# Adding weighted expert rows into a running sum in DRAM instead of keeping a table per token and choice

**Profile.** The page is one execution under the profiler, slowest core; times in us unless marked ns, Lnnn a source line. Parts: engine busy times, 40 slices in busy tenths (PEclk is TensorE's granted clock), DMA queues, the critical chain, the costliest instruction groups (busy, mean ns, idle before and its releaser), DMA issues.

```text
span 1823.7 us, 32206 instructions
## 1 busy us (share of the span) xinstructions
PE 1512.1 (83%) x10208; PEld 1088.7 (60%) x10208; DVE 1134.5 (62%) x2759; ACT 776.7 (43%) x1634; POOL 653.5 (36%) x621
## 2 busy tenths in 40 slices
PE   2347999999955789889997999989963999999991
PEld 2336888888954235435543544444433988888881
DVE  5553445554536888879986888778533455554555
ACT  1112444444412156655574556556642444444430
POOL 1463445555533204401341135030033354445541
PEclk9999999999986599999998999999985999999996
DMA  9923222222021321222122312121013222222226
GB/s 316 286 93 130 90 89 91 92 91 91 23 93 60 104 83 45 90 65 63 54 80 59 84 53 87 56 83 53 3 46 111 75 92 90 91 89 92 92 78 228
DMA packets 127904, 168.25 MB, mean 92 GB/s; under 512 B 15557, under 2 KB 112399, under 8 KB 126720
## 3 DMA queue, kind: packets, MB, share of 16 engines
q1 hardware_dynamic: 111344, 130.52, 23.0%
q0 software_dynamic: 12288, 32.14, 5.2%
q10 hardware_dynamic: 4160, 4.19, 0.6%
HBM read 100.70 MB, written 67.60 MB: 92 GB/s over the span
## 4 chain that ended last, share of the span: by engine, by line
PE 44%; DVE 11%; issue 4%; DMA 3%; ACT 2%; SPq 2%; POOL 1%; POOLq 0%; DVEq 0%; ACTq 0%
PE bank L488 9%; PE bank L475 9%; PE bank L971 6%; PE bank L884 6%; PE bank L943 5%; DVE MX L896 4%; PE bank L703 4%; SPq L812 2%; DMA GF<-token_out 1%; DVE BST L261 1%; PE bank L946 1%; PE bank L287 1%; ACT PR L956 1%; PE bank L887 1%; DVE XN L273 1%
## 5 line engine op out<-in xcount | busy, mean ns | idle before, releaser
L956 ACT ACTIVATE PR<-bank 128x512 f32<-128x512 f32 (+3 forms) x768 | 351.7, 491 | 236.1 <-PE bank L946 183.3
L896 DVE TENSOR_REDUCE MX<-bank 128x1 f32<-128x512 f32 (+3 forms) x768 | 384.5, 551 | 99.0 <-PE bank L887 54.2
L556 DVE CAST HH<-GE 128x512 fp32r<-128x512 f32 x256 | 139.0, 543 | 350.1 <-ACT GE L519 349.3
L488 PE MATMUL bank<-W2H,HH 128*128 128x256 f32 x1024 | 287.6, 281 | 11.2 <-DVE HL L558 11.2
L884 PE MATMUL bank<-STK,STQ 96*128 96x512 bf16 (+3 forms) x768 | 260.1, 349 | 43.7 <-DVE MX L896 28.9
L519 ACT ACTIVATE GE<-bank 128x512 f32<-128x512 f32 x256 | 151.9, 598 | 325.8 <-PE bank L475 311.1
L488 PE MATMUL bank<-W2H,HL 128*128 128x256 f32 x1024 | 285.4, 279 | 0.0
L488 PE MATMUL bank<-W2L,HH 128*128 128x256 f32 x1024 | 285.3, 279 | 0.0
L943 PE MATMUL bank<-STQ,STK 99*128 99x512 bf16 (+3 forms) x768 | 255.2, 337 | 16.2 <-ACT PR L956 10.2
L633 POOL DMA_INDIRECT token_out<-YS,GOAL x128 | 130.3, 1018 | 345.9 <-ACT YS L533 313.4
L884 PEld LDWEIGHTS bank<-STK,STQ 96*128 96x128 bf16 x768 | 76.9, 100 | 223.0 <-DVE MX L896 161.8
(11 more groups left out here) (140 smaller groups left out, 2348.0 us busy)
## 6 DMA issues: line engine op xcount, KB each, us to landing
WRAW<-in_L_ffn_w_dram SPq DMA_DIRECT2D x32, 1024.0 KB, 8.4
XR<-expert_rows SPq DMA_DIRECT2D x32, 514.0 KB, 4.2
qk_parts<-PT SPq DMA_DIRECT2D x32, 384.0 KB, 2.7
STQ<-qk_parts SPq DMA_DIRECT2D x192, 64.0 KB, 2.2
STK<-qk_parts SPq DMA_DIRECT2D x192, 64.0 KB, 2.2
expert_rows<-G SPq DMA_DIRECT2D x16, 514.0 KB, 10.3
token_out<-G SPq DMA_DIRECT2D x8, 1024.0 KB, 20.2
G<-token_out SPq DMA_DIRECT2D x8, 1024.0 KB, 5.5
```

The lines of the kernel that those rows point to most:

```text
L488: ins = nc.tensor.matmul(o, h[:, f % 4, rows], w[:, f, :], start=(f == 0 and t % 2 == 0 and i == 0), stop=(f == NF - 1 and i == 2), skip_g ...
L556: nc.vector.tensor_copy(HH[:, f % 4, :], GE[:, f % 2, :]).then_inc(s["h_hi"], 1)
L896: nc.vector.tensor_reduce(MX[:, c, h * TPB + q:h * TPB + q + 1], MAXB[n % 3][:, 0:cols], AX.X, ALU.max).then_inc(at["mx_red"], 1)
L956: nc.scalar.activation(PR[:, n % (2 * GH), 0:cols], STB[n % 2][:, 0:cols], ACT.Exp, scale=SCORE_SCALE).then_inc(at["exp"], 1)
```

**Old kernel.**

- time, median of 3 runs: 1830.02 us (1822.68 to 1830.41)
- profiled execution, span of the trace: 1823.7 us (no device time beside the span is given for it)
- TensorE matmul busy: 1512.1 us (83%)
- VectorE busy: 1134.5 us (62%)
- ScalarE busy: 776.7 us (43%)
- GpSimd busy: 653.5 us (36%)
- HBM read / written: 100.70 MB / 67.60 MB

**Task.**

```python
def moe(x):                                   # 4096 tokens, 8 experts, top 2, capacity 512
    scores = softmax(xf @ router_w)
    weights, experts = top_k(scores, 2)
    out = zeros_like(xf)
    for k in range(2):
        # per expert: the first 512 tokens that chose it, gelu(xe @ w1) @ w2, rows back to their tokens
        y = dispatch_compute(xf, experts[:, k], w1, w2, 512)
        out = out + y * weights[:, k][:, None]
    return out + bias

x = x + 0.5 * moe(layernorm(x))
x = x + attention(layernorm(x))
x = x + 0.5 * moe(layernorm(x))
```

**Change tried.**

`token_out` goes. Each phase has a running sum in DRAM (`token_sum0`, `token_sum1`) of 4096 rows and 512 spare rows. It starts as X with half the bias: GpSimd adds the bias a batch at a time (`start_pool`), and SyncE stores the batch (`start_sync`). A token's two weights travel with its row as two more columns, so `expert_rows` is 259 wide instead of 257. ScalarE multiplies by the weight as it copies from PSUM, in four pieces instead of two, and GpSimd's four indirect DMAs per block add into the sum; a row over capacity or empty goes to a spare row. After phase 0 X is loaded back from the sum. In phase 1 the last block is not scattered with addition: its rows of the sum are gathered to LASTR, the whole sum is copied DRAM to DRAM to the output, VectorE adds the weighted PSUM rows to LASTR, and these rows are scattered over the output. The filling of `token_out` with zeros at the start is gone, and the index that the routing scatter waits for is now announced after the weights are computed.

```diff
-        yt = nc.dram_tensor("token_out", [TOPK * TOK, D], F32, kind="Internal").ap()
+        acc = [nc.dram_tensor(f"token_sum{n}", [TOK + CAP, D], F32, kind="Internal").ap() for n in range(2)]
...
-            nc.vector.tensor_scalar(slt[:, :], flat, float(SLOTS), None, ALU.add).then_inc(s["route"], 1)
+            nc.vector.tensor_scalar(slt[:, :], flat, float(SLOTS), None, ALU.add)
...
             for c in range(TOPK):
-                ins = nc.vector.tensor_tensor(WV_[:, c, :], EW[:, c, :], RS[:, :], ALU.mult)
-            k.add(ins)
-            k.sync()
-            nc.vector.scalar_tensor_tensor(WP[:, bass.ds(b, 1), :].rearrange("p o n -> p (o n)"),
-                                           WV_[:, :, :].rearrange("p k t -> p (k t)"), 0.5,
-                                           OK[:, :, :].rearrange("p k t -> p (k t)"), ALU.mult, ALU.mult)
+                ins = nc.vector.scalar_tensor_tensor(xn[:, :, D + 1 + c], EW[:, c, :], 0.5, RS[:, :], ALU.mult, ALU.mult)
+            ins.then_inc(s["route"], 1)
...
             for k in range(TOPK):
                 sp.wait_ge(rt[ph][f"scattered{k}"], SCATTERED * NB)
                 row_sync(sp, s, 0, k)
+            for b in range(NB) if ph == 0 else (NB - 1,):
+                start_sync(sp, ph, b)
             with sp.Fori(0, NE - 1) as e:
...
-            for i in range(2):
-                nc.scalar.activation(YS[k][:, 2 * i:2 * i + 2, :], Y[i][:, :].rearrange("p (t n) -> p t n", t=2),
-                                     ACT.Copy).then_inc(s["y_evac"], 1)
+            for t in range(NS):
+                ins = nc.scalar.activation(YS[k][:, t, :], Y[t // 2][:, (t % 2) * D:(t % 2 + 1) * D], ACT.Copy,
+                                           scale=WS[:, k, t:t + 1])
+                if t % 2 == 1:
+                    ins.then_inc(s["y_evac"], 1)
...
             for t in range(NS):
                 nc.gpsimd.indirect_dma_start(
-                    out=yt[:, :], out_offset=bass.IndirectOffsetOnAxis(ap=GOAL[:, k, t:t + 1], axis=0),
-                    in_=YS[k][:, t, :], in_offset=None, bounds_check=SLOTS - 1, oob_is_err=False,
+                    out=acc[ph][:, :], out_offset=bass.IndirectOffsetOnAxis(ap=GOAL[:, k, t:t + 1], axis=0),
+                    in_=YS[k][:, t, :], in_offset=None, bounds_check=TOK + CAP - 1, oob_is_err=True, compute_op=ALU.add,
                 ).then_inc(s[f"y_out{k}"], 16)
+
+        def last_dve(dve):
+            s, k = ff[1], TOPK - 1
+            dve.wait_ge(s["down"], 4 + 2 * NF * NE)
+            dve.wait_ge(last["rows"], 16 * NS)
+            for t in range(NS):
+                nc.vector.scalar_tensor_tensor(LASTR[:, t, :], Y[t // 2][:, (t % 2) * D:(t % 2 + 1) * D], WS[:, k, t:t + 1],
+                                               LASTR[:, t, :], ALU.mult, ALU.add).then_inc(last["added"], 1)
+
+        def last_pool(pool):
+            k = TOPK - 1
+            pool.wait_ge(ff[1]["goal"], 2 * NE)
+            for t in range(NS):
+                nc.gpsimd.indirect_dma_start(
+                    out=LASTR[:, t, :], out_offset=None, in_=acc[1][:, :],
+                    in_offset=bass.IndirectOffsetOnAxis(ap=GOAL[:, k, t:t + 1], axis=0),
+                    bounds_check=TOK + CAP - 1, oob_is_err=True,
+                ).then_inc(last["rows"], 16)
+            pool.wait_ge(last["copied"], 16 * NB)
+            for t in range(NS):
+                pool.wait_ge(last["added"], t + 1)
+                nc.gpsimd.indirect_dma_start(
+                    out=out_rows, out_offset=bass.IndirectOffsetOnAxis(ap=GOAL[:, k, t:t + 1], axis=0),
+                    in_=LASTR[:, t, :], in_offset=None, bounds_check=TOK - 1, oob_is_err=False,
+                ).then_inc(out_done, 16)
...
+        def start_pool(pool, ph, b):
+            pool.wait_ge(ln["r1" if ph else "r0"]["xn"], TPB * (b + 1))
+            nc.gpsimd.tensor_tensor(xb(b), xb(b), FB[:, :].unsqueeze(1).to_broadcast([P, TPB, D]), ALU.add).then_inc(ff[ph]["biased"], 1)
+
+        def start_sync(sp, ph, b):
+            sp.wait_ge(ff[ph]["biased"], b + 1)
+            rows = acc[ph][bass.ds(b * SEQ, SEQ), :].rearrange("(t p) d -> p t d", p=P)
+            sp.dma_start(rows, xb(b)).then_inc(ff[ph]["begun"], 16)
...
+            pool.wait_ge(su["spare"], 32)
+            pool.wait_ge(s["begun"], 16 * NB)
             with pool.Fori(0, NE - 1) as e:
...
-            if pre and step in (0, 1):
-                combine_dve(dve, b + 1, step)
-            if pre and step in (9, 10):
-                combine_dve(dve, b + 1, step - 7)
...
+                if prev and step == 28:
+                    start_pool(pool, 1, b - 1)
...
-            for i in range(SLOTS // SEQ):
-                sp.dma_start(yt[i * SEQ:(i + 1) * SEQ, :].rearrange("(p r) d -> p (r d)", p=P),
-                             zeros).then_inc(su["y_filled"], 16)
...
-            for c, rows in enumerate((GF0, GF1)):
-                sp.wait_ge(ff[1][f"y_out{c}"], Y_OUT)
-                for b in range(NB):
-                    sp.dma_start(rows[b][:, :, :], y_rows(b, c)).then_inc(cb[1][f"in{b}"] if c else x_in[b], 16)
-            sp.wait_ge(out_done, 16 * NB)
+            for k in range(TOPK):
+                sp.wait_ge(ff[1][f"y_out{k}"], Y_OUT - (16 * NS if k else 0))
+            for b in range(NB):
+                sp.dma_start(out_rows[b * SEQ:(b + 1) * SEQ, :].rearrange("(p r) d -> p (r d)", p=P),
+                             acc[1][b * SEQ:(b + 1) * SEQ, :].rearrange("(p r) d -> p (r d)", p=P)).then_inc(last["copied"], 16)
+            sp.wait_ge(last["copied"], 16 * NB)
...
+            for b in range(NB):
+                start_pool(pool, 0, b)
             ffn_pool(pool, 0)
```

More of the change, by code:

```diff
@@ L65 @@
 K_ROW = K_OFF + TOPK * TPB
-K_END = K_ROW + NB * TPB
-NOWHERE = 4.0 * SLOTS
+K_SPARE = K_ROW + NB * TPB
+K_END = K_SPARE + NS
+DR = D + 1 + TOPK
 def shape_constants():
@@ L78, in shape_constants @@
     k[:, K_OFF:K_ROW] = np.repeat(np.arange(TOPK) * TOK - SLOTS, TPB)
-    k[:, K_ROW:K_END] = p[:, None] + P * np.arange(NB * TPB)[None, :]
+    k[:, K_ROW:K_SPARE] = p[:, None] + P * np.arange(NB * TPB)[None, :]
+    k[:, K_SPARE:K_END] = TOK + p[:, None] + P * np.arange(NS)[None, :]
     return k
@@ L172, in build @@
         SLT2 = sb("SLT2", [P, TOPK * TPB], U32)
-        WP = sb("WP", [P, NB, TOPK * TPB], F32)
+        ZERO = sb("ZERO", [P, NS * DR], F32)
         fctx = ExitStack()
@@ L182, in build @@
         W2L = sb("W2L", [P, NF, D], F32R, fctx)
-        XR = [sb(f"XR{k}", [P, NS, D + 1], F32, fctx) for k in range(TOPK)]
+        XR = [sb(f"XR{k}", [P, NS, DR], F32, fctx) for k in range(TOPK)]
         XEH = [sb(f"XEH{k}", [P, DH, CAP], F32R, fctx) for k in range(TOPK)]
@@ L192, in build @@
         GOAL = sb("GOAL", [P, TOPK, NS], U32, fctx)
-        GLATE = [sb(f"GF0{b}", [P, TPB, D], F32, fctx) for b in range(2, NB)]
+        WS = sb("WS", [P, TOPK, NS], F32, fctx)
+        LASTR = sb("LASTR", [P, NS, D], F32, fctx)
         fctx.close()
[L196 to L201, removed]
         ROPE = sb("ROPE", [P, 2, SEQ], F32)
@@ L216, in build @@
         RC = sb("RC", [P, 4, GH], F32)
-        A = sb("A", [P, TPB, D + 1], F32)
+        A = sb("A", [P, TPB, DR], F32)
         XNS, SLTS = (XN, A), (SLT, SLT2)
@@ L225, in gate @@
             eng.sem_inc(passed, 1)
-        su = sems("setup", "dma split zeros filled y_filled act")
+        su = sems("setup", "dma split zeros filled spare act")
         x_in, out_done = [sem(f"x_in{b}") for b in range(NB)], sem("out_done")
@@ L236, in build @@
         ff = [sems(f"ffn{n}", "w_in xe_in0 xe_in1 w1_hi w2_hi w1_lo w2_lo xe_tp xe_hi xe_lo "
-                              "up gelu h_hi h_lo down y_evac y_out0 y_out1 y_free0 y_free1 goal_link goal biased") for n in range(2)]
-        cb = [sems("comb0", "in0 in1 link"), sems("comb1", "in0 in1 in2 in3 link")]
+                              "up gelu h_hi h_lo down y_evac y_out0 y_out1 y_free0 y_free1 goal_link goal biased begun") for n in range(2)]
+        x_back, last = [sem(f"x_back{b}") for b in range(2)], sems("last", "copied rows added")
         at = sems("att", "rope_in const qkv qb swap cos sin rot p1 low p2 p3 parts_out0 parts_out1 parts_out2 v_ps vn v stk_in00 stk_in01 stk_in10 stk_in11 "
@@ L508, in w2_hi, with block_act @@
             nc.scalar.activation(W2H[:, f, :], WRAW2[:, f, :], ACT.Copy).then_inc(s["w2_hi"], 1)
-        def block_act(act, s, e, k, last):
+        def block_act(act, s, e, k, last, ends=False):
             n8 = 2 * NF * e + NF * k
@@ L529, in block_act @@
                         xe_act(act, s, e + 1, 0)
+            if ends:
+                return
             act.wait_ge(s["down"], 4 + n8 + NF)
             act.wait_ge(s[f"y_free{k}"], e + 1)
-            for i in range(2):
-                nc.scalar.activation(YS[k][:, 2 * i:2 * i + 2, :], Y[i][:, :].rearrange("p (t n) -> p t n", t=2),
-                                     ACT.Copy).then_inc(s["y_evac"], 1)
+            for t in range(NS):
```

(89 more changed lines are left out.)

22 lines of the change are left out of this document (9 added, 13 removed).

**Predicted.** The prediction took TensorE to bound the experts' blocks, with savings only at the seams. Gains of 31, 6.5, 8 and 5 us, less 6 us and 1 us a batch, were summed to -42 us: 1788 us, range 1773 to 1806.

**Outcome.** The kernel needs nearly the same time, 0.45% more.

The kernel after the change takes 1834.75 us (median of 4 runs, 1833.69 to 1837.92); before, 1827.76 us on the same chip. The ratio is 1.0045, with a 95% interval of 1.0027 to 1.0063: slower by about half a per cent, where 2.3% faster was forecast. The profiled execution has a span of 1832.0 us, 8.3 us longer than that of before.

What follows compares the result with a forecast made beforehand.

Steps and rivals of the forecast that it cites:

- four gains and two costs: Gains: end 31, phase 0 to attention 6.5, attention 8, setup 5 us; costs: expert 1's weights 6, routing signal 1 a batch.
- four times 1: Routing at the start: the later routing signal costs 1 us for each batch.
- the change only moves work of engines that wait: Experts' blocks: bound by TensorE, so the work moved there was given no cost in the sum.
- 10 us of costs: Start: 6 us for the second block's wait for expert 1's weights, and 1 us a batch for the later routing signal.
- The gain at the seams: Outside the experts' blocks: time comes off the path there, most at the end, 31 us, or 25 if DRAM to DRAM is slower.
- The charge was 6 us: Second block of phase 0: waits for expert 1's weights, which SyncE loads only behind GpSimd's 19 us of bias adds; 6 us.
- The 5 us expected from the setup without zeros: Kernel start: the setup without 8 MB of zeros gives back about 5 us.
- Eight of the 20 us of VectorE adds: Attention: 48 adds, 20 us of VectorE, go; 8 us counted, since only some stand on the chain.
- The 6.5 us of adds: Between phase 0 and attention: sixteen adds go, 6.5 us saved.
- The forecast's way to be slower: Experts' blocks: adding scatters at 3 us delay the weights' split, 14 blocks wait about 6 us each, about 1870 us; slower 0.05.
- 31 us or 25: Kernel end: output copy lands about when TensorE ends, end near 1793 us; 31 us saved, 25 if DRAM to DRAM is slower.
- the sum had 9 us: After the last matmul: one add, four scatters at 1.3 us each with gaps, a landing of 2.1 us; about 9 us.

**Why the prediction was wrong.**

It forecast 1788 us, 42 us less than before, from four gains and two costs; measured was 1834.75, half a per cent slower than before. (Its terms as stated, 31, 6.5, 8 and 5 us less 6 and four times 1, add up to 40.5 us and not to 42; that is too little to matter here.)

**The main cause.** What failed is the step "in the experts' blocks the change only moves work of engines that wait", and with it a sum that charged 10 us of costs in all. The gain at the seams is there, but five side effects of the change spend it all: 12.6 us for the bias adds on GpSimd ahead of the first block (taken away by moving them to VectorE), 14.8 us for the tiles' new addresses in SBUF (taken away by putting the tiles back), 7.7 us for the eviction in four pieces with the weight, 7.0 us for the addition in the scatter, and 6.2 us for the bias adds inside attention. They sum up to 48.3 us, each known to about 5 us. Four of them were not in the sum; the first was, at 6 us and for another reason. With all five taken away at once, and with them the weights, the addition and part of the bias, the kernel took 1783.82 us: 50.9 less than the change, 44 less than before.

That this is within 4 us of the forecast is in part luck. The forecast was for a kernel that does all of the work and pays 10 us of costs; its gains of 50.5 us came to about 44, in a kernel that leaves work out. Only two of the five can be had with nothing left out, the bias on VectorE and the tiles put back. Their 27.4 us would give about 1807 us if they add up, an estimate: no run has these two alone.

**The blocks.** TensorE was busy for 83% of the span before, ScalarE for 43% and GpSimd for 36%, so more work for the latter two looked free. But ScalarE's eviction stands between a block's last matmul and the next block's first activation. In four pieces it takes 1.55 us instead of 1.07, and TensorE's wait ahead of every second block's first down projection grew from 0.60 to 1.04 us. With the eviction alone put back to two pieces without the weight this wait was 0.56 us and the blocks together 5.8 us shorter. And the matmuls themselves changed pace: the 12 of one step of a down projection took 1.43 to 1.44 us instead of 1.39, because a 4 KB tile of zeros, wider rows and the removed tables had moved all tiles behind them. With the tiles back at their places they took 1.39 us again and the blocks together 13.1 us less. The diff shows no address; they follow from the sizes of the tiles. Together the blocks were 17 us longer than before.

**The start.** The charge was 6 us, for expert 1's weights that are loaded behind the bias. That wait never came: the second block took 23.73 us, like every second one after it. The place was right and the mechanism wrong. GpSimd's 18 us of bias adds held up a VectorE add of 4 elements per partition for 18.62 us, TensorE stood for 12.56 us and came back at half clock (granted clock 0.50). The same add takes 0.16 us when VectorE does the bias itself. The Trainium skill bears on it in "SBUF — State Buffer", section "Who interferes with whom": a VectorE instruction with two SBUF inputs contends with a GpSimd instruction that reads SBUF, and the pair of ports that they share is an exclusive lock. The trace agrees in kind (4.05 us for an add that takes 0.7, beside a bias add of 4.5 us; no delay for reductions that read PSUM). Here the wait went on over four GpSimd instructions in a row, and the VectorE add is recorded as starting 0.65 us ahead of the first of them, so the rows do not show which of the two came first. The 5 us expected from the setup without zeros did come: the first transposes of the experts started 7.3 us earlier, since GpSimd no longer stood for 7.91 us until its first scatters landed behind the zeros.

**Attention.** Eight of the 20 us of VectorE adds were counted as gain. The stretch became 7.4 us longer. Without the bias adds on GpSimd it took 808.7 us, as before the change (808.5); with all five costs away it took 803.8. So the adds were worth 4.7 us, a little over half of the 8, and only with the rest of the costs away.

**Between phase 0 and attention.** The 6.5 us of adds did go. The adding scatter gave 4 us back: it holds GpSimd for 1.67 us instead of 1.02, its landing takes 4.0 us instead of 2.5, and the path waits for four of them. From the last block's first eviction to attention's first statistics it took 22.9 us before, 20.5 after, and 16.9 with scatters that write instead of adding. The forecast's way to be slower had the adding scatter at 3 us, so that GpSimd's split of the next weights would come late. That didn't happen: with the addition taken away the blocks lasted as long.

**The end.** Forecast were 31 us or 25, measured 22.5. From the last matmul to the end of the kernel the sum had 9 us, measured were 17.7 (1814.3 to 1832.0 us). The steps that it named came out nearly as it had them: the copy takes 15.4 us from its first issue, where the sum had some 15, and from the add to the landing of the last scatter it is 7.6 us. Two things were missing. The copy starts 12.4 us behind the start of the block's eviction and not 7.9, because the scatters ahead of it add now; so it lands 5.2 us after the last matmul and not together with it, and the gather of the last block's rows, which the sum did not have, 0.8 us later still. With scatters that write the copy starts 8.8 us behind the eviction. And GpSimd, which now issues the kernel's last transfers, closes with a drain of 3.66 us that nothing runs beside.

What holds the gather up is the copy in front of it, and not its late row numbers, though these are written only in the middle of the last block. That can be read from the copy's issue (SyncE's timeline) and the last gather (chain of waits), after the change and with the tiles put back:

```profile
1804.08 3.46 SPq L1284 DMA_DIRECT2D out_dram<-token_sum  x4
...
1811.90 8.36 DMA LASTR<-token_sum,GOAL
```

```profile
1789.18 3.01 SPq L1287 DMA_DIRECT2D out_dram<-token_sum  x4
...
1795.92 9.68 DMA LASTR<-token_sum,GOAL
```

The last gather is issued 7.8 and 6.7 us after the copy, and lands 16.2 and 16.4 us after it. In the eight traces of kernels with this end it is issued 6.7 to 11.4 us after the copy and lands 16.2 to 17.2 us after it: a gather that is issued earlier behind the copy only waits longer. All this is read from traces; no run moved the copy, the gather or the last scatters.

**What to carry to other kernels.**

When a change adds or resizes tiles, compare the addresses of all tiles behind them, and look at the pace of unchanged matmuls: here that cost 14.8 us, as much as anything else in the change. Don't give GpSimd a run of adds in a stretch where VectorE has short ones with two SBUF inputs on the path, whatever the busy shares say; 18 us on an engine that was busy for 36% of the span cost 12.6. When the sum of a change is made at its seams, cost the steps that it lengthens inside the loop as well: 0.5 us more of eviction made every second block 0.5 us longer, and the kernel 7.7 us.

**What the hardware showed that was not expected.**

- Equal matmuls at the same granted clock of 1.00 differ by 3% in pace with the addresses of their tiles: 1.43 to 1.44 us for 12 of them, 1.39 with the tiles elsewhere. A shift of all of them by 32 bytes changed nothing.
- The contention works both ways: beside VectorE's adds of two SBUF inputs GpSimd's indirect scatters took 1.9 to 2.2 us instead of 1.0.
- An indirect scatter that adds costs GpSimd 1.67 us instead of 1.02, and lands in 4.0 us instead of 2.5.
- Behind a 4 MB copy from DRAM to DRAM a gather of 512 rows landed 16.2 to 17.2 us after the copy's first issue, whether its last part was issued 6.7 or 11.4 us after it.
- A kernel whose last transfers are GpSimd's ends with GpSimd's drain on the path: 3.66 us after the change, 6.28 with block scatters that write.
